# Multiplying a zeroed tile in front of 48 stages of the first and last turns

**Profiler page.** One profiled execution on the slowest core, in us unless ns is written; L12 is line 12 of the kernel. 1 busy time (PEld: TensorE's weight loads), 2 busy tenths in 40 slices (PEclk: granted clock), 3 DMA queues, 4 the chain that ended last, 5 costly groups with the idle time before them and its releaser, 6 DMA issues.

```text
span 1051.0 us, 24803 instructions
## 1 busy us (share of the span) xinstructions
PE 970.8 (92%) x8681; PEld 781.4 (74%) x8683; DVE 765.8 (73%) x1714; ACT 723.6 (69%) x1249; POOL 85.1 (8%) x94
## 2 busy tenths in 40 slices
PE   7779899999999999999999999999999999986754
PEld 4558687878787887878787878878787878764423
DVE  5245677879696978788796969787796969685643
ACT  1134596877879596868778695968687796957470
POOL 3001010000001010000000010100000010100000
PEclk9889999999999999999999999999999999998856
DMA  3722203022222122031222221130212222200200
GB/s 88 197 45 28 46 17 48 21 41 40 31 49 32 36 41 34 20 56 25 31 50 31 47 34 30 38 43 20 44 37 31 49 32 40 31 3 21 22 11 10
DMA packets 45867, 40.68 MB, mean 39 GB/s; under 512 B 6642, under 2 KB 45580, under 8 KB 45836
## 3 DMA queue, kind: packets, MB, share of 16 engines
q1 hardware_dynamic: 45836, 40.28, 21.7%
HBM read 10.28 MB, written 4.11 MB: 14 GB/s over the span
## 4 chain that ended last, share of the span: by engine, by line
PE 63%; ACT 21%; DVE 6%; issue 6%; DMA 2%; SPq 1%; ACTq 0%; POOL 0%; DVEq 0%
PE bank L1011 11%; PE bank L798 9%; PE bank L807 6%; PE bank L835 6%; ACT gpr L738 5%; PE pair L932 4%; ACT gpr L735 4%; PE pair L973 4%; ACT gpr L732 4%; PE bank L816 3%; PE bank L1028 3%; PE bank L988 3%; PE bank L1020 3%; ACT fpr L715 2%; PE pair L920 2%
## 5 line engine op out<-in xcount | busy, mean ns | idle before, releaser
L1210 DVE SCALAR_TENSOR_TENSOR gpr<-gpr,bank 128x1004 f32<-128x1004 f32 x128 | 151.6, 1197 | 81.8 <-ACT gpr L735 75.7
L1198 DVE TENSOR_REDUCE g_ext<-pair 128x4 f32<-128x1004 f32 x128 | 151.5, 1195 | 5.4 <-PE pair L932 5.3
L732 ACT ACTIVATE gpr<-pair 128x1004 f32<-128x1004 f32 x128 | 129.7, 1013 | 30.6 <-PE pair L973 28.2
L735 ACT ACTIVATE gpr<-gpr 128x1004 f32<-128x1004 f32 x128 | 133.6, 1044 | 0.0
L738 ACT ACTIVATE gpr<-gpr 128x1004 f32<-128x1004 f32 x128 | 131.1, 1038 | 0.4 <-DVE gpr L1210 0.4
L1011 PE MATMUL bank<-f_yt,w 128*128 128x251 f32 x512 | 124.5, 387 | 1.6 <-ACT h L761 0.9
L715 ACT ACTIVATE fpr<-pair 96x760 f32<-96x760 f32 x128 | 100.1, 802 | 8.4 <-PE pair L956 7.0
L1011 PEld LDWEIGHTS bank<-f_yt,w 128*128 128x128 f32 x512 | 93.2, 192 | 14.7 <-DVE lg L1249 3.1
L973 PE MATMUL pair<-g_Q,g_K 128*128 128x251 f16 x512 | 78.0, 276 | 7.2 <-ACT gpr L732 4.0
L932 PE MATMUL pair<-g_K,g_Q 128*128 128x251 f16 x512 | 73.7, 272 | 2.2 <-DMA g_K<-nl_ 1.7
L835 PE MATMUL bank<-gpr,g_V 128*32 128x251 f32 (+1 forms) x1024 | 64.8, 395 | 11.2 <-ACT gpr L738 11.0
(11 more groups left out here) (216 smaller groups left out, 2171.0 us busy)
## 6 DMA issues: line engine op xcount, KB each, us to landing
f_Q<-f_qh SPq DMA_DIRECT2D x32, 128.0 KB, 3.4
f_K<-f_kh SPq DMA_DIRECT2D x32, 128.0 KB, 3.8
g_Q<-g_qh SPq DMA_DIRECT2D x32, 128.0 KB, 3.5
g_K<-g_kh SPq DMA_DIRECT2D x32, 128.0 KB, 4.8
xs<-in_x SPq DMA_DIRECT2D x16, 128.0 KB
f_Q<-f_ql SPq DMA_DIRECT2D x16, 128.0 KB, 4.3
f_K<-f_kl SPq DMA_DIRECT2D x16, 128.0 KB, 4.5
g_Q<-g_ql SPq DMA_DIRECT2D x16, 128.0 KB, 5.4
```

The costliest lines, as they stand in the source:

```text
L732: ac.activation(slots, sco.bank(stage)[:, :, 0:2 * T], ACT.Ln).then_inc(g_log.sem, 1)
L735: ac.activation(slots, slots, ACT.Exp, scale=0.5).then_inc(g_dist.sem, 1)
L1198: ve.tensor_reduce(g.ext[:, :, 2 * n2:2 * n2 + 2].rearrange("p k j -> p j k"), sco.bank(stage)[:, :, 0:2 * T].rearrange("p h (k t) -> p h ...
L1210: ve.scalar_tensor_tensor(t, t, CLOSEST, shift[:, None, 0:2 * T].to_broadcast([P, 2, 2 * T]), ALU.max, ALU.subtract).then_inc(g_shift.sem, 1)
```

**Old kernel.**

| what | value |
|---|---|
| time, median of 3 runs | 1056.82 us (1052.64 to 1058.19) |
| time of the profiled execution | 1052.68 us |
| its span | 1051.0 us |
| TensorE (PE) busy | 970.8 us, 92% |
| VectorE (DVE) busy | 765.8 us, 73% |
| ScalarE (ACT) busy | 723.6 us, 69% |
| chain that ended last | PE 63%, ACT 21%, DVE 6%, issue 6% |

**Reference program.**

```python
h = _L0_tok_ref(x, ...)                       # causal filter of 32 taps, then two projections
h = h + _L0_attn_ref(_layernorm(h), ...)      # 16 heads of 16, causal, every fourth key masked, softmax
h = h + _L0_ffn_ref(_layernorm(h), ...)       # relu(h @ w1.T + b1) rounded to 8 bits, times w2, rounded
h = h + _L1_attn_ref(_layernorm(h), ...)      # softmax(-sqrt(|q - k|^2)), 16 heads
h = h + _L1_ffn_ref(_layernorm(h), ...)       # 8 experts share one matrix; the first 100 tokens of each are kept
return h
```

**Modification.** A table names 48 stages of the unrolled turns, with a number for each. In front of such a stage TensorE multiplies the zeroed tile that many times (512 columns each, 204 in all: 48 in turns 0 to 2, 156 in turns 16 to 18), into the bank that the stage itself then overwrites. The multiplications come after the stage's wait for its bank and before the wait for its inputs. The loop and the other engines' programs are unchanged.

```diff
+WARM = {
+    (0, "f_a2"): 1, (0, "f_a3"): 3, (0, "f_a5"): 1, (0, "f_m"): 4, (1, "f_b2"): 1, (1, "f_b7"): 2,
+    (1, "f_v1"): 1, (1, "f_n0"): 3, (1, "f_q"): 1, (1, "f_t2"): 15, (1, "ff_a0"): 2, (2, "g_t"): 1,
+    (2, "g_sq"): 2, (2, "g_a0"): 5, (2, "f_q"): 1, (2, "g_b2"): 2, (2, "g_b3"): 3, (16, "f_b0"): 1,
+    (16, "g_t"): 1, (16, "g_c7"): 2, (16, "g_sq"): 2, (16, "f_o"): 8, (16, "ff_a3"): 1, (16, "ff_b"): 2,
+    (17, "g_t"): 14, (17, "g_q"): 2, (17, "g_c7"): 5, (17, "g_sq"): 8, (17, "g_v1"): 3, (17, "g_a0"): 1,
+    (17, "g_u"): 3, (17, "g_a2"): 1, (17, "g_b1"): 8, (17, "moe0"): 1, (17, "count"): 9, (17, "g_near"): 6,
+    (17, "g_c0"): 2, (17, "g_c2"): 3, (18, "g_c4"): 4, (18, "g_c5"): 7, (18, "g_v0"): 1, (18, "g_v1"): 28,
+    (18, "g_n0"): 4, (18, "g_u"): 4, (18, "g_o"): 2, (18, "g_t2"): 15, (18, "moe0"): 2, (18, "count"): 6}
...
+            def keep_warm(turn, stage, it):
+
+                pool = next(p for p in (gen, sco, val) if stage in p.place)
+                bank_free(pool, turn, stage, it)
+                bank = pool.bank(stage)
+                for _ in range(WARM[turn, stage]):
+                    pe.matmul(bank[:, 0, :] if pool is sco else bank[:, :], spare[:, 0:P], spare[:, :], start=True, stop=True)
+
             for turn, stage, b, it in turns(pe, "tensor"):
                 layer, sig = (f, sf) if stage[0] in "ft" else (g, sg)
+                if (turn, stage) in WARM:
+                    keep_warm(turn, stage, it)
```

**Estimate beforehand.** TensorE was taken to bound the loop at full clock, leaving only fill and drain to gain. A 17 us gain less 5 us for delaying dummies made 12 us less: 1044.5 us, 8 times in 10 between 1037 and 1051.

**Outcome.** The kernel now needs 0.72% less time.

| | before | after |
|---|---|---|
| median of 15 runs each | 1054.75 us | 1046.74 us |
| ratio, 95% interval | | 0.9928 [0.9916, 0.9941] |
| span of the profiled execution | 1051.0 us | 1044.7 us |
| granted clock, mean of the span | 0.966 | 0.992 |

What follows compares the result with a forecast made beforehand.

Steps and rivals of the forecast that it cites:

- the forecast of faster: Whole kernel: 12 us less, 1044.5 us; faster by over 0.5% given 0.84, within 0.5% 0.12, slower 0.04.
- TensorE's clock falls while it waits for chains of short steps: Fill and drain: the matmuls behind such waits run at half speed, one projection taking 3.66 us instead of 1.91.
- The strongest way to be wrong: Last turn: clock falls anyway, 73 dummies take 34 us against some 18 of waits, about 1070 us; slower given 0.04.
- 15.4 us for the drain: Drain, four windows: busy time times missing clock, 3.3 + 1.6 + 6.2 + 4.3 us, nearly all on the path.
- The term for the exposed dummies: Stages waiting for their bank: some 37 dummies delay them by 8.5 us, of which 5 us reaches the end.
- The fill was forecast at 2 us: Fill: the long dip in front of f_t2 gives back some 2 us; the dip in turn 0 gives nothing.

**Why the forecast of faster was right, and its size too large.**

The main cause: in the last 24 us of the kernel the chain that ended last comes back to TensorE again and again, for 15.4 of the 24 us before the change, and there the dummies (the added multiplications of the zeroed tile) hold the granted clock at 2.4 GHz where it had been at 1.2. From g_v1 of the last turn (its last product with the values) to its last matmuls the trace before shows 24.10 us and the trace after 17.87, 6.23 us less. The two spans differ by 6.3 us: from the start of turn 1 on the trace after is 8.3 us shorter, and it had lost 2.0 us ahead of that, of which it is not shown how much is the change's. With the 61 dummies of the seven stages of this stretch alone the kernel took 0.9931 [0.9903, 0.9958] of the time before, as much as the whole change with its 204 (0.9928 [0.9916, 0.9941]). With the same 61 dummies cut from 512 columns to 16 the ratio was 0.9998 [0.9983, 1.0012].

Where the clock matters. The prediction said that TensorE's clock falls while it waits for chains of short steps, and that the matmuls behind such waits then run at half speed. Right: with the dummies the clock in the drain, read in four windows of 25 us, went from 0.80, 0.91, 0.57 and 0.64 to 1.00 as long as there is a matmul, and the output projection at the end from 3.66 to 1.89 us. The Trainium skill, page "TensorE: Matmul & The Clock Gate", section "What's actually happening", says that the array's clock has two rates, 1.2 and 2.4 GHz, and that how busy the array has been chooses between them. The runs agree: read in pieces of 2 us the clock is 0.50 or 1.00, or between them where it changes, and short dummies at the same places did not hold it.

The strongest way to be wrong, that the clock falls all the same and the dummies run at half speed, did not come in the drain: 28 of them took 6.22 us in a wait that had been 6.69, 0.22 us each. It came in turn 0 of this trace, where three took 1.46 us. In another kernel with the same dummies there they took 0.82, and from f_a0 to f_b0 kernels without any took 11.83 to 13.50 us, so what it cost is not known. It also came in the drain once 58 other dummies were gone: those in front of g_sq (the sums of squares) of turn 17 then took 3.01 us instead of 1.89.

The step that was mis-sized: 15.4 us for the drain, busy time times the missing clock, "nearly all of it on the path". From g_t of turn 17 (the start of its second layer) to the end the trace before shows 92.8 us and the trace after 85.0, 7.8 us less; in the kernel without the 58 dummies that were taken for delays it was 84.1, 8.7 us less. For the last 24 us the sum is exact: TensorE was busy 15.49 us (the second number of the row, a window of the trace before) at a granted clock of 0.60, which makes 6.2, and 6.23 came.

```profile
1021.00:1045.30 24.30, 15.49 (x69) 9.60 (x69) 6.30 (x25) 2.50 (x6) 0.00 (x0) 0.60 0.00 1
```

For the 63 us ahead of it, from g_t of turn 17 to g_v1 of turn 18, the sum was about 9 us (15.4 less 6.2), and the traces show 2.6 us of shorter stretches, and one that is 1.2 us longer. Three things held it back, each with its rows:

- From g_sq to the first scores of turn 17 a second chain takes nearly as long as TensorE's. Before, the chain that ended last went through TensorE there: the value projection took 3.78 us, and the scores started behind it without a wait. After, the projection took 1.99 us, but the stretch 6.95 us instead of 7.01: now a chain over ScalarE, VectorE and a transfer ends last, and TensorE waits 1.36 us for the transfer. Before, then after:

```profile
974.16 3.78 PE L798 MATMUL bank<-wg_v,g_yt 128*128 128x256 f32 x8
...
980.17 0.60 PE L932 MATMUL pair<-g_K,g_Q 128*128 128x251 f16 x4
```

```profile
972.54 0.64 PE L918 MATMUL bank<-sq,heads_of 128*32 128x126 f32 x16
973.10 1.99 PE L807 MATMUL bank<-wg_v,g_yt 128*128 128x256 f32 x8
...
979.49 0.60 PE L951 MATMUL pair<-g_K,g_Q 128*128 128x251 f16 x4 [1.36 <-DMA g_K<-nl_]
```

- From the end of g_v0 (the last turn's first product with the values) to g_v1 the path is ScalarE's, with one step of VectorE (ScalarE was busy 6.57 of the 7.00 us from 1014 to 1021 in the trace before). It can start when g_v0 ends, and that was 14.64 us after count of turn 17 before and 14.05 after: the full clock took g_v0 from 3.35 to 1.91 us, and the seven dummies of g_c5, which wait for that stage's bank and then run ahead of g_v0, took more than half of the gain away.
- Dummies behind a bank's wait are a delay and not a filling. Eight in front of g_b1 of turn 17 (a batch of its scores) added 1.73 us to it, behind a wait for the bank of 2.21 us that was the same before and after.

The term for the exposed dummies, some 37 of them for 5 us, was about right. Taking out 58, nearly all of these and the rest of turns 0 and 16, brought the ratio from 0.9928 [0.9916, 0.9941] to 0.9891 [0.9863, 0.9919]; the difference, 0.37%, is 3.9 us, and the two intervals just touch. In the kernel with these 58 alone four stretches were longer than before by 4.7 us together. It was no slower for that (0.9989 [0.9974, 1.0004]), since its last stretch was 2.8 us shorter in the same trace, with a part of the clock kept. So it is not clean proof of each: eight in front of f_o in turn 16 were a filling, and the clock fell there and in front of g_sq and g_v0 when the 58 were gone.

The fill was forecast at 2 us. The stretch that begins with the dip behind f_t2 gave 2.26; over all traces it took 822.62 to 823.47 us with these dummies and 825.56 to 826.34 without. Turn 1 ahead of it lost 0.5 us, and the stretch from turn 15 to g_t of turn 17, with 17 dummies of turn 16 where the clock had been full anyway, lost 1.16. With the 0.9 us of turn 0, of which it is not known whose they are, the fill and turn 16 together come to nothing, +0.3 us.

What stays open: the shares of the end and of the rest are not exactly additive. The end alone saved 0.69% and the whole change without it 0.33%, 1.0% together against 0.72%. In the trace of the kernel without the end's dummies the last stretch took 21.33 us, not 24.10, since the clock came back for three of its stages by itself, so that much of its 3.5 us was again the end (2.8 us in that trace). The kernel with only the 58 shows the same 21.33; the other executions of the two were not traced. Nor is it known what makes one execution of the same kernel longer than another: those after the change took 1043.74 us with a mean granted clock of 0.997 to 1050.78 us with 0.989.

**What to carry to other kernels.**

A clock that falls costs time only where TensorE itself is the path: multiply busy time by the missing clock there alone, stage by stage, and leave out the stretches in which a transfer or another engine's chain ends last. Dummies are free only where they start with the wait that they are to fill; behind a wait for their own output bank they add their whole length. In a kernel that drains through a serial chain, fill the waits at the end first: here 61 of 204 dummies gave as much as all of them. Further ahead, keep only those that fill a wait: the table with the lowest ratio here, 0.9891 [0.9863, 0.9919], had these 61 and 85 more (its interval overlaps that of the 61 alone, 0.9931 [0.9903, 0.9958]). Take out none that holds the clock for a stage on the path; eight that were taken out with the delays did.

**What the runs showed of the hardware that was not expected.**

The length of an idle time does not alone decide whether the clock falls. In front of f_o of turn 16 TensorE waited 2.16 us in the kernel before and, to the hundredth, in the one without 58 of the dummies; before, the projection behind it took 1.99 us at 1.00, in the other 2.53 us with 0.58 granted over the next three microseconds. In the two kernels with dummies at the end alone the same wait (2.17 and 2.16 us) was followed by 1.99 us. The row before:

```profile
932.38 1.99 PE L798 MATMUL bank<-wf_o,f_ot 128*128 128x256 f32 x8 [2.16 <-ACT f_ot L748]
```

And multiplying zeros is enough to hold it: the tile holds nothing else, and the clock read 1.00 throughout the 6.22 us in which TensorE did only that; in the same wait without dummies it had fallen to 0.50.
